# A four-layer attention and feed-forward network on eight cores: a wait among the opening loads, GpSimd sums, bf16 signs, merged value projections

## The chip, the cores and the metric

The kernel runs on all 8 cores of one Trainium2 chip (trn2). The batch of 16 sequences is split: each core computes two sequences and there is no traffic between cores. The metric is the device time in microseconds of the slowest core.

## The reference

Each sequence has 128 tokens of width 256 (`x`) and a context of 128 tokens (`ctx`). Four layers follow each other, each a cross-attention (or in one case a self-attention) and a feed-forward part:

- Layer 0: `W_fc` and ReLU on both the normalised `x` and `ctx`, then 16 heads of attention with `W_q`, `W_k`, `W_v` (width 16); its feed-forward part picks one of 8 small experts for each token by a gate and adds a low-rank update.
- Layer 1: latent attention of 16 heads over a 64-wide compressed context with rotary position parts and a look-back mask; then a normalised self-attention of 16 heads (called `1f` here, with `kv_d_w`, `q_d_w`, `k_u_w`, `q_u_w`, `rope_k_w`, `rope_q_w`) and a mixture of 8 experts (one shared, two of seven chosen).
- Layer 2: attention over the context without weights, then a linear layer with binarised weights.
- Layer 3: 32 heads of width 8 that share 8 key and value groups (`w_q`, `w_k`, `w_v`, `w_o`), then a feed-forward part of 640 with ternary weights, where `w_fc` and `w_proj` are replaced by a sign in {-1, 0, 1} times the mean absolute value, and the activation is the squared ReLU.

Matrices are float32 throughout. The ternary step of the reference reads:

```python
abs_mean = jnp.maximum(jnp.mean(jnp.abs(w)), 1e-05)
thr = 0.7 * abs_mean
q = jnp.where(w > thr, one, jnp.where(w < -thr, -one, jnp.zeros((), dtype=w.dtype)))
```

## The kernel before

Each engine has its own list of steps, written out by hand: `PE_ORDER` for TensorE, `DVE_ORDER` for VectorE, `ACT_ORDER` for ScalarE, `POOL_ORDER` for GpSimd (lines 87 to 165). A step is a name with the sequence (0 or 1) and, for some, a group of heads; for example `('1f rows', 0)`. An engine runs its list strictly in order and each step waits on semaphores for what it reads. The two sequences are interleaved, so that one sequence's products stand beside the other's softmax. TensorE writes into two rings of PSUM buffers, two of 1024 columns (`score_psum`) and four of 512 (`general_psum`); a job waits until its buffer was emptied.

SyncE issues nearly all loads (lines 414 to 439), in this order: first rows `x`, first weight (`fc`, 259 KB), first transposed context, key and query weight of layer 0 (`k0`, `q0`, 256 KB each), second rows, second transposed context, value weight, and then all later weights, some 14 MB. Its only wait in these lines is the one for the stores at the end.

Steps that the change and the prediction name:

- `0 zT`, `0 ref`, `0 sup`, `0 k`, `0 q` (lines 1263 to 1307): the opening. TensorE transposes the normalised rows, multiplies rows and context by `fc`, then by `k0` and `q0`. `WARM` (line 195) puts products with ones ahead of some jobs. `0 s` gives the scores; VectorE's first operation on them is the reduction at line 800.
- Centring. A layer norm's mean subtraction is folded into the weights: TensorE sums a weight over its 256 input rows with a matrix of ones (`mean_of`, line 1183; jobs `prep c sel`, `prep c dq`, `prep c in`, `prep c q`, `prep c fc`) and VectorE subtracts the mean (`centre`, line 784). `ctx mean` does the same for the transposed context.
- `prep 2` (lines 597 and 870) and `prep 2T`: the binarised weight of layer 2. `prep 3`: the ternary weights of layer 3.
- `1 kv` (line 1440) and `3 v` (line 1570): values of the latent attention and of layer 3, both products of the transposed context with 64 columns.
- `1f rows` (line 1506): rows of keys, queries and values of layer 1's self-attention. The weight `up` has blocks of zeros, so that a product over all 128 rows of `qcT` gives keys (rows 64 to 127) and queries (rows 0 to 63).
- `1f s`, `1f t`, `1f av`: scores, transposed exponentials and weighted sums of that attention. VectorE takes the rows' peaks (line 816), GpSimd subtracts them (line 530).
- `3f h` (line 1587), its ReLU on ScalarE (line 735), its square on VectorE (line 1111), `3f out` and `store`: the end.

Of the kernel before, what the change touches and what calls it, by code (L numbers as in the profile page):

```python
# [23 lines left out]
P = 128  # L24
# [18 lines left out]
SLOT = 32  # L43

# [13 lines left out]
W1_NAMES = [("kvc", KB * KVC), ("dq", KB * QC)]  # L58
# [6 lines left out]
W3_NAMES = [("q", KB * WIDTH), ("k", KB * WIDTH), ("v", KB * G3 * HD3), ("o", KB * WIDTH)]  # L65
# [7 lines left out]
def columns(tile, names):  # L73
# [150 lines left out]
def program(nc, A):  # L226
    score, general = Ring(jobs(True), 2), Ring(jobs(False), 4)

    with ExitStack() as ctx:
# [1490 lines left out]
```

## Time and profile before

| | us |
|---|---|
| median of the runs shown | 187.1 |
| all runs shown | 186.96, 187.1, 205.88 |
| the profiled execution's own time | 188.11 |
| span of its slowest core (core 6) | 186.2 |
| spans of the eight cores | 181.8 to 186.2 |
| TensorE busy | 171.3 (92%) |
| VectorE busy | 121.4 (65%) |
| ScalarE busy | 91.2 (49%) |
| GpSimd busy | 63.3 (34%) |

The run of 205.88 us is not compared with the others. Engines are called PE (TensorE matrix products), PEld (its weight loads), DVE (VectorE), ACT (ScalarE), POOL (GpSimd) and SP (SyncE); L12 is line 12 of the kernel. Matrix products are pipelined and their ends modelled, so consecutive pieces overlap a little; the distance between the starts of two groups, or a piece of the chain of waits, is the better price. An f32 matrix product appears as two instructions, a transpose as one.

### The profile page before, as it was taken

The numbers are of one execution on the slowest core, as the hardware profiler recorded it, in microseconds if no ns is written. First come the engines' busy times: TensorE is split into PE (matmuls) and PEld (weight loads), VectorE is DVE, ScalarE is ACT, GpSimd is POOL, SyncE is SP. The second block draws the span as 40 slices with busy tenths as digits, with TensorE's granted clock in tenths as the row PEclk, the third lists the DMA queues.
The fourth block names the chain that finished last, engine by engine and source line by source line (L and its number), as shares of the span: only waits on it lengthen the run. The fifth ranks groups of instructions, "written<-read, shape, count | busy, mean of one in ns | idle before, by whom it ended". The sixth has DMA issues, their size and how long they took to land.

```text
span 186.2 us, 3808 instructions; the slowest of 8 cores (181.8 to 186.2 us)
## 1 busy us (share of the span) xinstructions
PE 171.3 (92%) x1284; PEld 129.7 (70%) x1284; DVE 121.4 (65%) x544; ACT 91.2 (49%) x229; POOL 63.3 (34%) x96
## 2 busy tenths in 40 slices
PE   7399799999799999999988999999998989999894
PEld 7398779867366879594766775455876657696893
DVE  1015829888999999971396726648727697773531
ACT  3023687847454399867234652323315264774230
POOL 4011400216529217090081722200013399882200
PEclk9759999999999999999999999999999999999999
DMA  5999999969930000000000000000000000000001
GB/s 74 260 219 322 222 322 310 308 217 360 328 126 2 0 5 0 0 0 4 0 0 0 5 2 4 0 0 0 0 0 4 2 0 4 0 2 4 0 4 56
DMA packets 5891, 14.73 MB, mean 79 GB/s; under 512 B 2288, under 2 KB 4080, under 8 KB 5360
## 3 DMA queue, kind: packets, MB, share of 16 engines
q1 hardware_dynamic: 5728, 14.41, 26.5%
q8 instruction: 11, 0.18, 0.4%
q10 hardware_dynamic: 144, 0.07, 0.1%
q14 instruction: 8, 0.07, 0.1%
HBM read 14.22 MB, written 0.26 MB: 78 GB/s over the span
## 4 chain that ended last, share of the span: by engine, by line
PE 68%; DVE 17%; POOL 4%; DMA 4%; issue 3%; ACT 2%; SPq 0%; DVEq 0%
PE general_psum L1130 13%; PE score_psum L1145 8%; PE general_psum L1145 7%; PE general_psum L1137 6%; POOL prob_rows L530 4%; PE score_psum L1329 4%; PE general_psum L1496 4%; DMA w<-in_w 4%; PE general_psum L1561 4%; PE general_psum L1416 3%; DVE prob_rows L816 2%; PE general_psum L1389 2%; PE score_psum L1137 2%; PE score_psum L1357 2%; PE score_psum L1179 2%
## 5 line engine op out<-in xcount | busy, mean ns | idle before, releaser
L476 POOL TENSOR_TENSOR rstd<-var_eps,minus_half 128x1 f32<-128x1 f32 (+1 forms) x18 | 10.5, 587 | 72.4 <-DVE var_eps L768 72.3
L1130 PE MATMUL general_psum<-const,prob_rows 128*128 128x128 f32 x194 | 27.0, 277 | 1.5 <-POOL prob_rows L530 1.0
L530 POOL TENSOR_TENSOR prob_rows<-prob_rows,peak 128x512 f32<-128x512 f32 x24 | 24.2, 1040 | 7.3 <-DVE peak L816 7.3
L1130 PEld LDWEIGHTS general_psum<-const,prob_rows 128*128 128x128 f32 x194 | 21.5, 141 | 6.7 <-POOL prob_rows L530 4.2
L816 DVE CUSTOM_DVE_ANT_0 prob_rows<-score_psum,mask 128x128 f32<-128x128 f32 x96 | 20.9, 286 | 2.9 <-PE score_psum L1357 2.6
L655 ACT ACTIVATE probs<-general_psum 128x512 f32<-128x512 f32 x28 | 15.6, 599 | 7.4 <-PE general_psum L1130 6.9
L1145 PE MATMUL score_psum<-wm,zT 128*128 128x512 f32 x32 | 14.4, 592 | 0.0
L562 ACT ACTIVATE big<-general_psum 128x512 f32<-128x512 f32 x16 | 9.2, 594 | 9.0 <-PE general_psum L1130 8.2
L562 ACT ACTIVATE zT<-general_psum 128x256 f32<-128x256 f32 x16 | 6.1, 383 | 13.3 <-PE general_psum L1130 13.1
L538 POOL TENSOR_TENSOR prob_rows<-prob_rows,inverse 128x512 f32<-128x512 f32 x8 | 8.1, 1041 | 13.1 <-DVE inverse L939 13.1
L639 ACT ACTIVATE prob_rows<-prob_rows,peak 128x128 f32<-128x128 f32 x34 | 10.6, 391 | 2.4 <-DVE peak L816 2.4
L816 DVE DVE_READ_ACCUMULATOR2_ANT peak<- 128x1 f32 x130 | 10.8, 83 | 0.0
L1145 PEld LDWEIGHTS score_psum<-wm,zT 128*128 128x128 f32 x32 | 5.8, 190 | 5.8 <-issue 5.7
L1416 PE MATMUL general_psum<-probs,values 128*32 128x128 f32 x256 | 9.0, 276 | 0.1
L653 ACT ACTIVATE probs<-general_psum 128x512 f32<-128x512 f32 (+1 forms) x14 | 7.0, 548 | 2.3 <-PE general_psum L1130 2.2
L1416 PEld LDWEIGHTS general_psum<-probs,values 128*32 128x32 f32 x256 | 7.0, 109 | 1.6 <-issue 1.0
L816 DVE CUSTOM_DVE_ANT_0 prob_rows<-score_psum,causal 128x128 f32<-128x128 f32 x32 | 6.9, 285 | 1.7 <-PE score_psum L1179 1.7
L1329 PE MATMUL score_psum<-kcT,big 128*128 128x128 f32 x64 | 8.0, 278 | 0.0
L1329 PEld LDWEIGHTS score_psum<-kcT,big 128*128 128x128 f32 x64 | 7.5, 192 | 0.6 <-issue 0.6
L1477 PE MATMUL score_psum<-w_query,qcT 96*128 96x512 f32 x16 | 7.7, 604 | 0.0
L1496 PE MATMUL general_psum<-w_out,big 128*128 128x256 f32 x32 | 7.6, 386 | 0.0
L1154 PE MATMUL general_psum<-ones 128*128 128x128 f32 x32 | 6.6, 368 | 1.0 <-POOL ones L462 1.0
(260 smaller groups left out, 373.8 us busy)
## 6 DMA issues: line engine op xcount, KB each, us to landing
wm<-in_wm SPq DMA_DIRECT2D x1, 3072.0 KB, 29.9
w1o<-in_w1o SPq DMA_DIRECT2D x1, 2560.0 KB, 15.4
w1q<-in_w1q SPq DMA_DIRECT2D x1, 1280.0 KB, 11.6
w3f<-in_w3f SPq DMA_DIRECT2D x1, 1280.0 KB, 19.5
w1f<-in_w1f SPq DMA_DIRECT2D x1, 842.0 KB, 19.2
w<-in_w SPq DMA_DIRECT2D x1, 832.0 KB, 21.2
w<-in_w SPq DMA_DIRECT2D x3, 256.0 KB, 7.2
w_query<-in_qr SPq DMA_DIRECT2D x1, 384.0 KB, 15.0
```

What stands on the lines that cost most here:

```text
L476: G.tensor_tensor(rstd[s][:, 0:n], var_eps[s][:, 0:n], minus_half[:, 0:n], ALU.pow).then_inc(power_out[s], 1)
L530: G.tensor_tensor(part, part, spread(top[:, a * 4:a * 4 + 4], P), ALU.subtract).then_inc(rows_lowered[s], 1)
L562: S.activation(out, source(bank), ACT.Copy).then_inc(emptied(*job), 1)
L639: ins = S.activation(rows_p[:, own], rows_p[:, own], ACT.Exp, scale=-1.0, bias=top[:, i:i + 1])
L655: S.activation(probs_of(s, layer, g, a)[:, 0:n], bank[:, 0:n], ACT.Exp, scale=-1.0).then_inc(emptied(*job), 1)
L816: ins = V.tensor_tensor_reduce(out=out[:, own], in0=bank[:, own], in1=mask[:, :], scale=scale, scalar=worst, op0=ALU.add, op1=ALU.min, acc ...
L1130: ins = T.transpose(bank[:, b * P:b * P + P], source[:, b * P:b * P + P], ident)
L1137: ins = T.matmul(bank[:, m * P:m * P + P], w[:, b * cols + m * P:b * cols + m * P + P], actT[:, b * P:b * P + P], start=(b == 0), stop=(b ...
L1145: ins = T.matmul(out, actT[:, b * P:b * P + P], w[:, b * cols + at:b * cols + at + wide], start=(b == 0), stop=(b == n - 1))
L1329: ins = T.matmul(bank[:, i * P:(i + 1) * P], big[s][:, h * P:h * P + P], kcT[s][:, :], start=True, stop=True)
L1416: ins = T.matmul(bank[SLOT * row:SLOT * (row + 1), at * P:(at + 1) * P], values[s][:, v * SLOT:(v + 1) * SLOT], held[:, i * P:i * P + P], ...
L1496: ins = T.matmul(bank[:, 0:WIDTH], big[s][:, at:at + P], w_out[:, pair * WIDTH:(pair + 1) * WIDTH], start=(pair == 0), stop=(pair == H1 // ...
```

## The change

SyncE waits, after the first three loads, until `fc` has landed; then it issues the second sequence's rows and context ahead of `k0` and `q0`. Nothing else of its order is changed. GpSimd adds the two halves of what is summed in `prep c in`, `prep c q` and `ctx mean`, so that TensorE has one product with ones where it had two. The signs of `fc` of layer 3 are written as bf16 into a tile of their own and summed as bf16. `3 v` is gone: its weight stands beside the latent one in `w1`, and `1 kv` gives both; layer 3's values and keys get places of their own, in tiles that are free by then (`w0`, `w1q`). The weight `up` loses its zeros and `1f rows` multiplies each half of the rows by itself. `3f h` is handed on in two pieces. `1f route` is split into two steps, `mask1` shares `above`, `w2f` shares `fc`'s place. The four lists are written anew (two thirds of the lines differ a little) and five warming products are added.

```diff
-W1_NAMES = [("kvc", KB * KVC), ("dq", KB * QC)]
+W1_NAMES = [("kvcv", KB * 2 * KVC), ("dq", KB * QC)]
...
-W1F_NAMES = [("ln1", KB), ("ln2", KB), ("first", KB * 2 * P), ("up", 3 * P + WIDTH), ("o", KB * WIDTH),
+W1F_NAMES = [("ln1", KB), ("ln2", KB), ("first", KB * 2 * P), ("up", P + WIDTH), ("o", KB * WIDTH),
...
 PE_ORDER = [
...
+    ('1 out', 1, 1), ('1f s', 0), ('1f zT', 1), ('prep 2T',), ('1f kq', 1), ('1f rows', 1), ('1f t', 0, 0),
+    ('1f t', 0, 1), ('1f qk', 1), ('1f av', 0, 0), ('1f s', 1), ('1f ao', 0, 0), ('prep c fc',), ('1f o', 0),
+    ('1f t', 1, 0), ('1f out', 0), ('1f t', 1, 1), ('1f h', 0), ('1f av', 1, 0), ('1f router', 0), ('1f ao', 1, 0),
...
-WARM = {('0 zT', 0): 9, ('0 ref', 0): 1, ('0 k', 0): 3, ('1 zT', 0): 2, ('2 s', 1, 0): 1, ('3 s', 0, 0): 2,
-        ('3 s', 1, 0): 2, ('3f zT', 1): 1}
+WARM = {('0 zT', 0): 9, ('0 ref', 0): 1, ('0 k', 0): 4, ('1 zT', 0): 2, ('1 qc', 0): 1, ('0f mod', 1): 2,
+        ('1 qc', 1): 1, ('2 s', 1, 0): 1, ('3 s', 0, 0): 2, ('3 s', 1, 0): 2, ('3f zT', 1): 1}
...
             sp.dma_start(x_in[0][:, :], A["x"][0]).then_inc(x_loaded[0], 16)
-            for name, at in (("fc", AT_FC), ("k0", AT_K), ("q0", AT_Q)):
-                sp.dma_start(w0[:, at], A["w0"][:, at]).then_inc(loaded[name], 16)
-                if name == "fc":
-                    sp.dma_start(cxT[0][:, :], A["ctxT"][0]).then_inc(cxT_loaded[0], 16)
+            sp.dma_start(w0[:, AT_FC], A["w0"][:, AT_FC]).then_inc(loaded["fc"], 16)
+            sp.dma_start(cxT[0][:, :], A["ctxT"][0]).then_inc(cxT_loaded[0], 16)
+            sp.wait_ge(loaded["fc"], 16)
             sp.dma_start(x_in[1][:, :], A["x"][1]).then_inc(x_loaded[1], 16)
             sp.dma_start(cxT[1][:, :], A["ctxT"][1]).then_inc(cxT_loaded[1], 16)
+            for name, at in (("k0", AT_K), ("q0", AT_Q)):
+                sp.dma_start(w0[:, at], A["w0"][:, at]).then_inc(loaded[name], 16)
...
+                elif name == "prep c q":
+                    for t in range(STREAMS):
+                        moved(pool, "0 k", t)
+                    pool.wait_ge(loaded["w3"], 16)
+                    G.tensor_tensor(q_sum, W3["q"][:, 0:WIDTH], W3["q"][:, WIDTH:2 * WIDTH], ALU.add).then_inc(q_added, 1)
+                elif name == "ctx mean":
+                    for t in range(STREAMS):
+                        moved(pool, "0 v", t)
+                    pool.wait_ge(cxT_loaded[s], 16)
+                    G.tensor_tensor(ctx_sum[s], cxT[s][:, 0:P], cxT[s][:, P:2 * P], ALU.add).then_inc(ctx_added[s], 1)
...
                 elif name == "prep c q":
-                    pe.wait_ge(loaded["w3"], 16)
-                    mean_of((name,), W3["q"])
+                    pe.wait_ge(q_added, 1)
+                    mean_of((name,), q_sum, 1)
                 elif name == "prep c fc":
                     pe.wait_ge(w3f_ready, 1)
-                    mean_of((name,), W3F["fc"])
+                    pe.wait_ge(memsets_done, 1)
+                    mean_of((name,), signs[:, :], lhs=ones_signs)
...
-                    done(rows_out(bank[:, 0:KVC], cxT[s], W1["kvc"], KVC), name, s)
+                    done(rows_out(bank[:, 0:2 * KVC], cxT[s], W1["kvcv"], 2 * KVC), name, s)
...
-                    T.matmul(bank[:, 0:3 * P], qcT[s][:, :], W1F["up"][:, 0:3 * P], start=True, stop=True)
-                    rows_out(bank[:, 3 * P:4 * P], zT[s], W1F["first"], 2 * P, at=P)
-                    done(T.matmul(bank[:, 512:512 + WIDTH], qcT[s][:, :], W1F["up"][:, 3 * P:3 * P + WIDTH], start=True, stop=True), name, s)
+                    T.matmul(bank[:, 0:2 * P], qcT[s][LATENT:P, :], W1F["up"][LATENT:P, 0:2 * P], start=True, stop=True)
+                    T.matmul(bank[:, 512:512 + P], qcT[s][0:LATENT, :], W1F["up"][0:LATENT, 0:P], start=True, stop=True)
+                    T.matmul(bank[:, 512 + 2 * P:1024], qcT[s][0:LATENT, :], W1F["up"][0:LATENT, P:P + WIDTH], start=True, stop=True)
+                    done(rows_out(bank[:, 512 + P:512 + 2 * P], zT[s], W1F["first"], 2 * P, at=P), name, s)
...
-                elif name == "3 v":
-                    bank = warmed(name, s)
-                    pe.wait_ge(loaded["w3"], 16)
-                    vacant(name, s)
-                    done(rows_out(bank[:, 0:G3 * HD3], cxT[s], W3["v"], G3 * HD3), name, s)
...
+                        if m == FIRST_HIDDEN - 1:
+                            ins.then_inc(first_hidden[s], 1)
```

In the lists before, `prep c q` and `prep c fc` stood around `1f kq` and `1f rows` of sequence 1, `prep 2T` stood behind `1f zT` of sequence 0, and `prep 2` stood ahead of `0 av` in ScalarE's list.

## Rows read from the trace of the kernel before

**Rows 1.** The page: busy us of each engine, share of the span, instructions.
```profile
PE 171.3 (92%) x1284; PEld 129.7 (70%) x1284; DVE 121.4 (65%) x544; ACT 91.2 (49%) x229; POOL 63.3 (34%) x96
```

**Rows 2.** The list of cores: span and mean granted TensorE clock.
```profile
core 1: 181.8 us, clock 1.000
...
core 4: 184.1 us, clock 1.000
...
core 6: 186.2 us, clock 0.982
core 7: 183.1 us, clock 1.000
```

**Rows 3.** Core 6, start: timeline (start us, us), and one window (length, busy, PEclk).
```profile
8.38 2.04 PE L1137 MATMUL general_psum<-zT,w 128*128 128x128 f32 x8 [2.10 <-DMA w<-in_w]
...
10.00:15.00 5.00, 5.00 (x28) 5.00 (x28) 1.00 (x4) 1.14 (x4) 1.28 (x2) 0.58 0.98 230
...
17.62 1.22 DVE L800 TENSOR_REDUCE peak<-score_psum 128x8 f32<-128x1024 f32 x1 [1.17 <-PE score_psum L1179]
```

**Rows 4.** Core 1, start: timeline of TensorE and of VectorE.
```profile
9.11 1.16 PE L1137 MATMUL general_psum<-tB,w 128*128 128x128 f32 x8
...
13.17 1.22 DVE L800 TENSOR_REDUCE peak<-score_psum 128x8 f32<-128x1024 f32 x1 [1.17 <-PE score_psum L1179]
```

**Rows 5.** Core 4, start: timeline of VectorE.
```profile
15.46 1.22 DVE L800 TENSOR_REDUCE peak<-score_psum 128x8 f32<-128x1024 f32 x1 [1.17 <-PE score_psum L1179]
```

**Rows 6.** DMA issues, first weight on cores 7, 1, 0 (last: us to landing); SP timeline.
```profile
w<-in_w SPq DMA_DIRECT2D x1, 259.0 KB, 3.6
...
w<-in_w SPq DMA_DIRECT2D x1, 259.0 KB, 4.9
...
w<-in_w SPq DMA_DIRECT2D x1, 259.0 KB, 7.5
...
1.17 0.42 SPq L417 DMA_DIRECT2D w<-in_w  x1
```

**Rows 7.** Waits of ScalarE on core 7 (us in total, times, longest).
```profile
ACT w2f L601 <- DMA w2f_rows<-in_w2f: 2.6, 1, 2.6
```

**Rows 8.** Windows of core 6: length, busy PE PEld DVE ACT POOL, PEclk, DMA.
```profile
45.00:57.00 12.00, 10.32 (x56) 6.24 (x55) 11.24 (x43) 6.58 (x15) 6.17 (x12) 1.00 0.65 222
57.00:92.00 35.00, 34.95 (x223) 26.05 (x225) 26.09 (x106) 23.91 (x62) 13.27 (x14) 1.00 0.00 1
92.00:108.00 16.00, 14.53 (x131) 10.76 (x132) 13.06 (x78) 7.04 (x17) 8.77 (x9) 1.00 0.01 2
```

**Rows 9.** Core 6, the chain that ended last (start us, us, what).
```profile
85.13 0.84 PE score_psum L1511 x2
85.97 0.44 PE score_psum L1145 x4
86.41 0.43 PE score_psum L1513 x2
...
151.88 1.07 PE score_psum L1357 x8
...
179.27 4.33 PE general_psum L1145 x20
```

**Rows 10.** Core 6, timeline of TensorE: `prep c fc`, then `3 v`.
```profile
96.88 2.40 PE L1190 MATMUL score_psum<-w3f,ones 128*128 128x512 f32 x8
...
106.78 0.56 PE L1145 MATMUL general_psum<-w,cxT 128*128 128x64 f32 x4
```

**Rows 11.** Core 6, timeline of VectorE and GpSimd.
```profile
5.15 0.41 DVE L773 TENSOR_SCALAR z<-x_in,mean_var,rstd 128x256 f32<-128x256 f32 x1 [0.74 <-POOL rstd L476]
...
94.28 4.03 POOL L530 TENSOR_TENSOR prob_rows<-prob_rows,peak 128x512 f32<-128x512 f32 x4 [0.17 <-DVE peak L816]
...
96.65 0.69 DVE L788 SCALAR_TENSOR_TENSOR w<-general_psum,w 128x512 f32<-128x512 f32 x1
97.25 1.20 DVE L773 TENSOR_SCALAR z<-x,mean_var,rstd 128x256 f32<-128x256 f32 x1
```

More of the change, by code:

```diff
@@ L43 @@
 SLOT = 32
+FIRST_HIDDEN = 3
 GROUP = 8
@@ L136 @@
     ('0 zT', 0), ('0 sup', 0), ('0 ref', 0), ('0 q', 0), ('0 sup', 1), ('0 ref rows', 0), ('0 zT', 1), ('0 v', 0),
[17 rows of a table removed]
[17 rows of a table added]
 ]
 POOL_ORDER = [
-    ('0 ask', 0), ('0 ask', 1), ('0 z', 0), ('0 ref rows', 0), ('prep sel',), ('0f ask', 0), ('0 z', 1),
-    ('0 ref rows', 1), ('1 ask', 0), ('0f ask', 1), ('masks', 1), ('1 ask', 1), ('masks', 0), ('1 p', 0, 0),
[5 rows of a table removed]
+    ('0 ask', 0), ('0 ask', 1), ('0 z', 0), ('prep sel',), ('0 ref rows', 0), ('0f ask', 0), ('0 z', 1),
+    ('0 ref rows', 1), ('1 ask', 0), ('ctx mean', 0), ('0f ask', 1), ('masks', 0), ('1 ask', 1), ('masks', 1),
[6 rows of a table added]
 ]
@@ L258, in program @@
         W3, W3F = columns(w3, W3_NAMES), columns(w3f, W3F_NAMES)
+        w2f = W0["fc"]
         w_query = sb("w_query", H1 * P)
@@ L278, in program @@
         values, values1 = sb_each("values", H0 * SLOT), sb_each("values1", KVC)
+        values3 = [W0["q"][:, s * G3 * SLOT:(s + 1) * G3 * SLOT] for s in range(STREAMS)]
+        keys3 = [w1q[:, s * KB * HPG * P:(s + 1) * KB * HPG * P] for s in range(STREAMS)]
+        signs, ones_signs = sb("signs", KB * FF3, BF16), sb("ones_signs", P, BF16)
         qcT, kcT = sb_each("qcT", P), sb_each("kcT", P)
@@ L291, in program @@
         above, below = sb_each("above", P), sb_each("below", P)
-        mask1, mask2, mask3 = (sb_each(n, P) for n in ("mask1", "mask2", "mask3"))
+        mask2, mask3 = (sb_each(n, P) for n in ("mask2", "mask3"))
+        mask1 = above
+        in_sum, q_sum = W0["k"][:, 0:WIDTH], W0["k"][:, WIDTH:2 * WIDTH]
+        ctx_sum = [W0["v"][:, s * P:(s + 1) * P] for s in range(STREAMS)]
         prob_rows, probs = sb_each("prob_rows", 2 * GROUP * P), sb_each("probs", 4 * 4 * P)
@@ L495, in _ @@
                     ins.then_inc(sel_ready, 1)
+                elif name == "prep c in":
+                    for t in range(STREAMS):
+                        moved(pool, "0 k", t)
+                    pool.wait_ge(in_scaled, 1)
+                    first = W1F["first"]
+                    G.tensor_tensor(in_sum, first[:, 0:WIDTH], first[:, WIDTH:2 * WIDTH], ALU.add).then_inc(in_added, 1)
+                elif name == "prep c q":
+                    for t in range(STREAMS):
+                        moved(pool, "0 k", t)
+                    pool.wait_ge(loaded["w3"], 16)
+                    G.tensor_tensor(q_sum, W3["q"][:, 0:WIDTH], W3["q"][:, WIDTH:2 * WIDTH], ALU.add).then_inc(q_added, 1)
+                elif name == "ctx mean":
+                    for t in range(STREAMS):
+                        moved(pool, "0 v", t)
+                    pool.wait_ge(cxT_loaded[s], 16)
+                    G.tensor_tensor(ctx_sum[s], cxT[s][:, 0:P], cxT[s][:, P:2 * P], ALU.add).then_inc(ctx_added[s], 1)
                 elif name == "0 z":
@@ L1406, in _ @@
                             if g == 2 * pair and a == 0:
-                                moved(pe, {"0": "0 v", "1f": "1f qk", "3": "3 v"}[layer], s)
+                                moved(pe, {"0": "0 v", "1f": "1f qk", "3": "1 kv"}[layer], s)
                                 vacant(name, s, pair)
-                            held = probs_of(s, layer, g, a)
+                            held, weights = probs_of(s, layer, g, a), (values3 if layer == "3" else values)[s]
                             for i in range(4):
@@ L1415, in _ @@
                                     v, at, row = small_head(g, n), n % 4 // 2 * 2 + g, n // 4 * 2 + n % 2
[L1416 removed]
+                                ins = T.matmul(bank[SLOT * row:SLOT * (row + 1), at * P:(at + 1) * P], weights[:, v * SLOT:(v + 1) * SLOT],
                                                held[:, i * P:i * P + P], start=True, stop=True)
@@ L1591, in _ @@
                     vacant(name, s)
-                    done(blocks_out(bank, W3F["fc"], FF3, zT[s], FB3), name, s)
+                    for m in range(FB3):
+                        for b in range(KB):
+                            ins = T.matmul(bank[:, hidden_at(m):hidden_at(m) + P], W3F["fc"][:, b * FF3 + m * P:b * FF3 + m * P + P], zT[s][:, b * P:b * P + P],
+                                           start=(b == 0), stop=(b == KB - 1))
+                        if m == FIRST_HIDDEN - 1:
+                            ins.then_inc(first_hidden[s], 1)
+                    done(ins, name, s)
                 elif name == "3f out":
@@ L1597, in _ @@
                     vacant(name, s)
-                    done(rows_out(bank[:, 0:WIDTH], big[s][:, 1024:1024 + FF3], W3F["proj"], WIDTH, FB3), name, s)
+                    for b in range(FB3):
+                        if b == FIRST_HIDDEN:
+                            pe.wait_ge(relu_squared[s], 2)
+                        ins = T.matmul(bank[:, 0:WIDTH], big[s][:, 1024 + b * P:1024 + b * P + P], W3F["proj"][:, b * WIDTH:(b + 1) * WIDTH],
+                                       start=(b == 0), stop=(b == FB3 - 1))
+                    done(ins, name, s)
 OF_STREAM = [("x", (P, WIDTH), F32), ("ctx", (P, WIDTH), F32), ("ctxT", (P, WIDTH), F32), ]
```

95 lines of the change are left out of this document (59 added, 36 removed), and 107 rows, old and new, of tables (ACT_ORDER, DVE_ORDER, PE_ORDER, POOL_ORDER).

## The prediction

> **What bounds the kernel now.** I read the page first. The span is 186.2 us on the slowest core [rows 2], and TensorE is busy 92% of it [rows 1]. The profiled execution's own time is 188.1 us, so 1.9 us lie around the span; I make the sum against 188.1. It stands 1.0 us above the median of the runs shown, 187.1, and I come back to that below.
>
> Next the list of cores. They run the same program, yet core 1 needs 181.8 us, core 4 184.1 and core 6 186.2 [rows 2]. The reader should ask where 4.4 us arise, so I went to the timeline of the start on each. On core 6 the first products with the first weight (step `0 ref`) begin at 8.38 us, after 2.10 us idle for that weight's DMA, and eight of them last 2.04 us. From 10 to 15 us the granted clock is 0.58, and sequence 0's first score reduction on VectorE begins at 17.62 [rows 3]. On core 1 nothing waits for a weight: `0 k` begins at 9.11 and that reduction at 13.17 [rows 4]. The difference, 17.62 - 13.17 = 4.45, is the difference of the spans (4.4). Span less reduction start is 168.6 us on both, and on core 4 too (184.1 - 15.46) [rows 2, 5]. So whatever delays the start on the slowest core reaches the end in full. Behind the start, the chain of waits is mostly TensorE; the windows show where it isn't. From 57 to 92 us TensorE is busy 34.95 of 35; from 45 to 57 it is VectorE that is full (11.24 of 12, TensorE 10.32); from 92 to 108 both are loaded (14.53 and 13.06 of 16) [rows 8].
>
> **SyncE's wait.** Before, seven transfers of the opening are issued without a pause, and the 259 KB of the first weight land 3.6 us after issue on core 7, 4.9 on core 1 and 7.5 on core 0 [rows 6]. With issue at 1.17 that is 4.8, 6.1 and 8.7 us. The change holds back four issues (second rows, second transposed context, key weight, query weight) and, behind them in SP's queue, every later weight, until the first has landed. No run shows the weight with less beside it; I take 5.6 us, between the two early cores' 4.8 and 6.1.
>
> What is late next is the key weight `k0`. It is now third behind the wait, each issue takes 0.42 us and a short gap [rows 6], so it is issued about 1.0 us after the first weight lands. Its own landing I bound by the same three rows, 3.6 and 7.5, and take core 1's 4.9: 5.6 + 1.0 + 4.9 = 11.5 us. Core 1 wants it at 9.11 [rows 4], so that core loses 2.4 us, and I add 0.4 for a clock that falls in the idle time (nothing to 0.9, which is what eight cold products lose, 2.04 against the 1.16 of core 1's `0 k` row [rows 3, 4]). Its reduction begins at 13.17 + 2.8 = 16.0. Core 4, whose reduction begins at 15.46 [rows 5], reaches its keys late enough not to wait. The slowest core then starts its reduction at 16.0 instead of 17.62: a gain of 1.6 us, with ends 2.1 (only core 4's 15.46 left) and a loss of 1.1 (first weight at 6.1, `k0` after 7.5: 14.6, 5.5 behind core 1's 9.11, so 18.7).
>
> A row shows 3.6 us as the quickest landing of such a weight. The Trainium skill (DMA: Bandwidth & Descriptors, Anatomy of one DMA) puts a transfer at about 2.0 us fixed plus its bytes over 436 GB/s, and its Rules for kernel authors advise to issue early and wait late, which speaks against splitting the opening; by its figures the 512 KB from the second rows to `k0` would be there some 3.2 us after issue, an estimate of 9.8 us, and the sum would be 183.6. The early cores' landings here lie above the page's formula, so I stay with rows.
>
> Behind SP's wait the later weights shift by some 1 to 2 us while the compute starts earlier. The first to matter is `w2f`: on core 7 ScalarE already waits 2.6 us for it [rows 7], while that core started like core 1 and ends 1.3 us later (183.1 against 181.8, [rows 2]), so 1.3 us of such a wait are covered. The change puts that step (`prep 2`) two steps later in ScalarE's order, behind `0 av` and `1 kv`. It can cost only cores that start early, which have 2 us in hand against the slowest; I count nothing, at most 1.5.
>
> **TensorE's work.** From the chain's rows, TensorE takes 0.44 us for four instructions of 128 columns (two f32 products) and 0.43 for two of 256 (one) [rows 9].
> - `ctx mean`: GpSimd adds the halves, one product stays of two: 0.22 each. One lies under VectorE's stretch before 57, so 0.2 counts.
> - `prep c q`: one product of 256 columns, 0.4. `prep c in` halves too, but moves from under VectorE's stretch into TensorE's: its 0.4 saved is no gain and 0.4 is added.
> - `prep c fc` on bf16 signs: eight instructions begin at 96.88 and last 2.40 [rows 10]. No row has a bf16 product. Half the instructions at the same pace would be 1.1; nothing saved is the other end. As the pace may rise as well I take 0.8 left, 1.4 saved.
> - `3 v` merged into `1 kv`: four instructions of 64 columns last 0.56 with their overlap [rows 10]; I price them at 0.4, a little under the 0.44 of four with 128. Two such jobs go, and `1 kv` grows from 64 to 128 columns, 0.44: 0.7 saved.
> - `1f rows`: 0.84 + 0.44 + 0.43 = 1.71 now. The zero halves go, and products on rows 64 to 127 can run beside those on rows 0 to 63: eight instructions on 32 rows each, 512 columns, take 1.07 in all, about a third of their serial time [rows 9]. 256 columns beside 384 leave about 1.1: 0.6 saved, twice, 1.2; nothing if they don't overlap.
> - Warm-ups: five more, at 0.22 [rows 9] 1.1 us; each is ahead of a job that waits for a copy or a weight. I count 0.1, at most 1.1.
>
> Sum of work off the stretches behind 57 us: 0.2 + 0.4 - 0.4 + 1.4 + 0.7 + 1.2 - 0.1 = 3.4 us, the upper end. Not all is on the path. From 57 to 92: `ctx mean` 0.2, `1f rows` 0.6, `prep 2T` (four transposes of 128 columns) moved behind the stretch 0.4, `prep c in` -0.4: 0.8. From 92 to 108 the path is VectorE: ranks, `prep c q`'s centring of 0.69, `1f z` of 1.20, then the rotation [rows 11]. The centring leaves the path, 0.7, and the transposes and weighted sums of sequence 0 now stand ahead of sequence 1's keys, worth 0.3: 1.0. From 108 on TensorE is full again; it loses 0.8 of `3 v` and has done some of its work earlier, but takes in `prep c q` and `prep c fc` and waits for GpSimd's subtractions of sequence 1 (four in 4.03 us [rows 11]); net 0.6. Together 2.4, with ends 0.8 (only the first stretch) and 3.4.
>
> **Edits at nothing.** `3f h` in two pieces: in the chain, `3f out` of both sequences is one unbroken piece of TensorE, 4.33 us from 179.27 [rows 9]; it waits for no squaring, as each sequence's is covered by the other's products. If that cover were short, the split would be worth some 0.4. GpSimd's four sums: a two-operand operation on 512 columns takes 1.0 us (four in 4.03 [rows 11]); two sums have 256 columns and two 128, so 1.5 us in all at that pace and 4 at most, in stretches where GpSimd waits for work. Queued behind them are `0f ask`, `1 ask` and `1 p`, wanted later. The merged values' two small extra ScalarE copies fit in its idle time before `0 t` and `1 zT`. The mask's own buffer, the keys' new buffer, the split of `1f route` and the order of `3f z` move no bound.
>
> The sum: 188.1 - 1.6 - 2.4 = 184.1 us. The start term fixes the slowest core by the key weight instead of by an unlucky first weight, so the profiled execution's extra 1.0 us isn't carried over: against the median it is a gain of 3.0 us, 1.6%.
>
> **Rivals.**
> - TensorE bounds throughout, and `k0` is in time: 188.1 - 2.1 - 3.4 = 182.6 us. For it: 92% busy. Against it: the VectorE stretches.
> - `k0` lands as late as core 0's first weight, and the wait only changes its place: 188.1 + 1.1 - 2.4 = 186.8. For it: the latencies of 7.5.
> - SyncE's wait doesn't hasten the first weight, since the neighbours' traffic is what slows it: 188.1 - 2.4 = 185.7. Against it: within one execution the cores differ by 3.9 us though all carry the same load.
> - GpSimd's sums slow VectorE where VectorE bounds. `1f z` took 1.20 us while GpSimd ran its subtractions, the same operation at the start 0.41 [rows 11]. Two thirds lost of up to 4 us, of which at most 1.6 lies where VectorE is full: 185.7. The Trainium skill (GPSIMD Engine Reference, Specifications) says the two share their SBUF interfaces; by that the trace agrees.
> - Slower than before: the weights behind SP's wait. If `w2f` lands so late that ScalarE waits more than 1.3 + 4.0 = 5.3 us, everything behind `prep 2` is late and the gain is gone; at 7 us it is 188.1 + 1.7 = 189.8. Core 7's 2.6 plus a shift of 2 is 4.6, less what the later place gives.
>
> **Chances.** Forecast 0.38; TensorE throughout 0.30; late `k0` 0.11; no hastening 0.08; GpSimd against VectorE 0.09; slower 0.04. The range of 181.8 to 186.9 leaves out the better end of the second and the last case. About 2% is what a measurement of this kernel can tell from no change, 183.4 here: most of the second case and a third of the first lie below it, 0.38. The slower side, above 190.8, has 0.02; the rest, 0.60, is within.
>
> **What would show it.** The first weight by 6 us on all cores and `0 ref` straight behind its copy; an idle TensorE before `0 k` with the key weight's DMA as releaser; spread of the spans under 2 us; span less first reduction near 166.2 instead of 168.6; `1f rows` near 1.1 us and `prep c fc` under 1.1; no wait before `3f out`. The forecast is wrong if `0 k` never waits (then lower), or if VectorE's stretches lengthen by GpSimd's sums.

## The result, and the profile after

The changed kernel takes 193.85 us (median of four executions) beside 187.64 us of the kernel before on the same chip: ratio 1.031, 95% interval [1.026, 1.036]. It is slower, and the forecast of 184.1 us (181.8 to 186.9) missed by 9.8 us and on the wrong side. (One execution in several, whatever the kernel, is disturbed on one die by a much lower clock; one of the four here is, without which the median is 193.5 us, and the ratios and the whole table of experiments leave such executions out, while the medians quoted in the expectations include them.)

The page's busy line of the changed kernel, to be held against [rows 1], and its shares of the chain of waits:

```profile
PE 170.2 (88%) x1278; PEld 129.6 (67%) x1278; DVE 122.3 (64%) x546; ACT 91.6 (48%) x233; POOL 65.9 (34%) x101
...
PE 49%; DVE 19%; POOL 15%; DMA 7%; issue 6%; ACT 2%; SPq 1%; POOLq 0%; DVEq 0%
PE general_psum L1182 10%; DMA w<-in_w 7%; PE score_psum L1197 6%; POOL prob_rows L566 5%; DVE prob_rows L858 5%; PE general_psum L1189 5%; PE general_psum L1618 4%; PE general_psum L1472 3%; PE general_psum L1197 3%; PE score_psum L1385 3%; PE score_psum L1646 2%; PE score_psum L1413 2%; PE general_psum L1659 2%; POOL prob_rows L574 2%; PE general_psum L1552 2%
```

TensorE's work has indeed become less (170.2 us against 171.3), but the span has grown by 6.2 us, and 7% of the chain is now a weight's DMA. The list of cores says where to look:

```profile
core 1: 191.0 us, clock 0.973
core 2: 188.3 us, clock 0.991
...
core 6: 182.7 us, clock 1.000
core 7: 192.4 us, clock 0.973
```

The spread is 9.7 us, where it was 4.4 [rows 2] and I had foreseen under 2. The timeline of the start of core 7, the slowest: first SyncE's issues, then TensorE's work (start, duration, what ran, and in brackets the idle time ahead of it with its releaser).

```profile
1.63 0.43 SPq L435 DMA_DIRECT2D cxT<-in_ctxT  x1
6.90 0.33 SPq L437 DMA_DIRECT2D x_in<-in_x  x1
7.27 0.43 SPq L438 DMA_DIRECT2D cxT<-in_ctxT  x1
7.74 0.90 SPq L440 DMA_DIRECT2D w<-in_w  x2
```

```profile
7.02 1.13 PE L1189 MATMUL general_psum<-zT,w 128*128 128x128 f32 x8 [0.25 <-DMA w<-in_w]
7.98 1.06 PE L1189 MATMUL general_psum<-cxT,w 128*128 128x128 f32 x8
8.88 1.06 PE L1206 MATMUL general_psum<-ones 128*128 128x128 f32 x8
14.85 2.05 PE L1189 MATMUL general_psum<-tB,w 128*128 128x128 f32 x8 [4.91 <-DMA w<-in_w]
16.69 1.91 PE L1189 MATMUL general_psum<-tA,w 128*128 128x128 f32 x8
18.39 1.92 PE L1189 MATMUL general_psum<-cxT,w 128*128 128x128 f32 x8
20.24 1.18 PE L1231 MATMUL score_psum<-big,zT 32*128 32x256 f32 x16
```

The first weight is there by 7 us on every core: `0 ref` starts at 6.17 to 7.02, where core 6 started it at 8.38 before [rows 3] and core 0 at 8.79. That part of the change does what it says. But `k0` is issued only at 7.74 and TensorE waits 4.91 us for it. Behind the pause each group of eight products takes 1.9 to 2.05 us instead of 1.06 to 1.16: the windows give a clock of 0.50 from 15 to 20 us, which is the lower level (1.2 GHz). Sequence 0's first score reduction starts at 21.46 us, against 17.62 on the slowest core of before [rows 3]: 3.84 us lost.

```profile
15.00:20.00 5.00, 5.00 (x24) 5.00 (x24) 1.36 (x4) 0.63 (x2) 1.05 (x3) 0.50 0.94 218
...
68.00:73.00 5.00, 5.00 (x29) 4.95 (x30) 2.20 (x13) 0.75 (x2) 0.50 (x1) 0.66 0.01 3
```

(Columns of a window: its length, then busy us and instructions of TensorE, its weight loads, VectorE, ScalarE and GpSimd, then the granted clock, DMA share and GB/s.) The second line shows a clock that falls again. Span less first reduction is 170.9 us on core 7 (168.6 before); the loss is around 68 us. TensorE there, and GpSimd:

```profile
64.27 1.88 PE L1533 MATMUL score_psum<-w_query,qcT 96*128 96x512 f32 x4
67.87 0.58 PE L1242 MATMUL general_psum<-w,ones 128*128 128x128 f32 x2 [1.71 <-POOL w L531]
68.24 3.54 PE L1385 MATMUL score_psum<-kcT,big 128*128 128x128 f32 x16
...
72.92 1.95 PE L1385 MATMUL score_psum<-kcT,big 128*128 128x128 f32 x16
```

```profile
59.83 0.18 POOL L543 CAST seg_f<-seg_i 128x1 f32<-128x1 int32 x1
...
61.21 1.25 POOL L546 TENSOR_SCALAR mask<-keep_i 128x128 f32<-128x128 uint8 x1
62.52 1.90 POOL L547 TENSOR_SCALAR mask<-pad_i 128x128 f32<-128x128 int32 x1
...
66.68 0.72 POOL L521 TENSOR_TENSOR w<-w1f 128x256 f32<-128x256 f32 x1
67.36 0.45 POOL L531 TENSOR_TENSOR w<-cxT 128x128 f32<-128x128 f32 x1
```

TensorE stands 1.71 us before `ctx mean` 1 because GpSimd's sum for it (L531, only 0.45 us long) is queued behind eight operations of `masks` 1 and the sum of `prep c in`. After that pause `1 s` 0 0 takes 3.54 us, while the same sixteen instructions of `1 s` 0 1 take 1.95. On cores 0, 1, 5 and 7 it is so (3.04 to 3.54 us; span less first reduction 170.6 to 170.9); on cores 2, 3, 4 and 6 the pause is as long, but the group takes 1.95 us (clock 1.00 around it on core 2) and that difference is 168.8 to 169.3.

### The profile page after: what moved, and what is told of

Its sections match the earlier page's. It is cut to its first block, busy times and chain, and to the rows that moved or that the text cites. A ratio compares the mean times of both kernels' runs of the same rounds, so it can differ in the third digit from the quotient of the medians.

```text
span 192.4 us, 3811 instructions; the slowest of 8 cores (182.7 to 192.4 us)
## 1 busy us (share of the span) xinstructions
PE 170.2 (88%) x1278; PEld 129.6 (67%) x1278; DVE 122.3 (64%) x546; ACT 91.6 (48%) x233; POOL 65.9 (34%) x101
## 4 chain that ended last, share of the span: by engine, by line
PE 49%; DVE 19%; POOL 15%; DMA 7%; issue 6%; ACT 2%; SPq 1%; POOLq 0%; DVEq 0%
PE general_psum L1182 10%; DMA w<-in_w 7%; PE score_psum L1197 6%; POOL prob_rows L566 5%; DVE prob_rows L858 5%; PE general_psum L1189 5%; PE general_psum L1618 4%; PE general_psum L1472 3%; PE general_psum L1197 3%; PE score_psum L1385 3%; PE score_psum L1646 2%; PE score_psum L1413 2%; PE general_psum L1659 2%; POOL prob_rows L574 2%; PE general_psum L1552 2%
## 5 line engine op out<-in xcount | busy, mean ns | idle before, releaser
L858 DVE CUSTOM_DVE_ANT_0 prob_rows<-score_psum,mask 128x128 f32<-128x128 f32 x64 | 13.8, 288 | 2.8 <-PE score_psum L1413 2.6
L1385 PE MATMUL score_psum<-kcT,big 128*128 128x128 f32 x64 | 9.5, 312 | 0.0
L1385 PEld LDWEIGHTS score_psum<-kcT,big 128*128 128x128 f32 x64 | 9.2, 226 | 0.4 <-issue 0.4
L1206 PE MATMUL general_psum<-ones 128*128 128x128 f32 x42 | 8.3, 348 | 1.0 <-POOL ones L481 1.0
L858 DVE CUSTOM_DVE_ANT_0 prob_rows<-score_psum,above 128x128 f32<-128x128 f32 x32 | 7.1, 286 | 3.2 <-PE score_psum L1385 3.1
L1206 PEld LDWEIGHTS general_psum<-ones 128*128 128x128 f32 x42 | 7.6, 259 | 1.1 <-POOL ones L481 1.0
## 6 DMA issues: line engine op xcount, KB each, us to landing
w<-in_w SPq DMA_DIRECT2D x1, 768.0 KB, 18.7
w_query<-in_qr SPq DMA_DIRECT2D x1, 384.0 KB, 14.9
```

The lines of the kernel that those rows point to most:

```text
L858: ins = V.tensor_tensor_reduce(out=out[:, own], in0=bank[:, own], in1=mask[:, :], scale=scale, scalar=worst, op0=ALU.add, op1=ALU.min, acc ...
L1206: T.matmul(bank[:, 0:P], ones[:, :], ones[:, :], start=True, stop=True)
L1385: ins = T.matmul(bank[:, i * P:(i + 1) * P], big[s][:, h * P:h * P + P], kcT[s][:, :], start=True, stop=True)
```

## Experiments

Theory: the loss is two waits, each with a stretch of low clock behind it. (1) `k0` behind SyncE's wait. (2) GpSimd's sum of the second context behind the masks. Rivals: the new order of transfers makes `k0` late by itself; the new orders on VectorE and TensorE cost the middle; GpSimd's work slows VectorE.

All in one table. The first eight experiments ran on one chip, e9 to e12 on another, each beside the kernel before. The times are medians of two executions for e2, three or four for the changed kernel, e1, e3, e5 and e8, and five to eleven for the rest. "Slowest" and "fastest" are the medians, over the executions of a kernel, of its slowest and its fastest core's span; "rest" is span less first reduction in the profiled execution, over the eight cores.

| kernel | us | ratio to before [95%] | slowest | fastest | rest |
|---|---|---|---|---|---|
| before | 187.0 | | 185.1 | 181.8 | 168.4-169.9 |
| changed | 193.5 | 1.031 [1.026, 1.036] | 191.7 | 182.7 | 168.8-170.9 |
| e1_old_issue | 188.9 | 1.012 [0.993, 1.030] | 187.1 | 182.6 | 169.3-171.0 |
| e2_only_wait | 192.0 | 1.029 [1.014, 1.043] | 190.2 | 184.1 | (disturbed) |
| e3_sums_first | 189.8 | 1.016 [1.006, 1.027] | 187.9 | 181.3 | 167.6-168.1 |
| e4_both | 186.7 | 1.000 [0.996, 1.004] | 184.9 | 181.1 | 167.9-168.2 |
| e5_no_wait | 189.5 | 1.012 [1.007, 1.018] | 187.7 | 182.6 | 169.0-171.2 |
| e6_keys_ahead | 187.2 | 1.001 [0.998, 1.005] | 185.4 | 182.6 | 168.9-171.0 |
| e7_old_vector_order | 187.2 | 0.999 [0.995, 1.002] | 185.4 | 180.9 | 167.7-168.3 |
| e8_warm | 191.2 | 1.022 [1.017, 1.026] | 189.3 | 183.1 | 169.0-169.6 |
| e9_keys_sums | 185.1 | 0.989 [0.986, 0.992] | 183.3 | 181.0 | 167.7-168.1 |
| e10_before_keys | 189.5 | 1.014 [1.009, 1.019] | 187.7 | 181.9 | 168.6-171.3 |
| e11_all | 184.8 | 0.987 [0.983, 0.991] | 183.0 | 181.2 | 167.7-168.1 |
| e12_fc_later | 185.9 | 0.993 [0.990, 0.995] | 184.1 | 181.7 | 168.1-170.2 |

**e1_old_issue**: the changed kernel with the seven issues of before, in their old order and without the wait.

```diff
-            sp.dma_start(w0[:, AT_FC], A["w0"][:, AT_FC]).then_inc(loaded["fc"], 16)
-            sp.dma_start(cxT[0][:, :], A["ctxT"][0]).then_inc(cxT_loaded[0], 16)
-            sp.wait_ge(loaded["fc"], 16)
+            for name, at in (("fc", AT_FC), ("k0", AT_K), ("q0", AT_Q)):
+                sp.dma_start(w0[:, at], A["w0"][:, at]).then_inc(loaded[name], 16)
+                if name == "fc":
+                    sp.dma_start(cxT[0][:, :], A["ctxT"][0]).then_inc(cxT_loaded[0], 16)
             sp.dma_start(x_in[1][:, :], A["x"][1]).then_inc(x_loaded[1], 16)
             sp.dma_start(cxT[1][:, :], A["ctxT"][1]).then_inc(cxT_loaded[1], 16)
-            for name, at in (("k0", AT_K), ("q0", AT_Q)):
-                sp.dma_start(w0[:, at], A["w0"][:, at]).then_inc(loaded[name], 16)
```

> The changed kernel with SyncE's issue order of before and no wait in it; all else as changed. Theory A (the opening: the key weight, issued behind the wait, lands 4 to 5 us too late) expects the first score reduction of the slowest core back at 15 to 18 us and 186 to 189 us in all, against 193.9 with the wait. Theory B (the loss sits in the middle, where TensorE waits for GpSimd's sum of sequence 1's context and then runs at a low clock) expects 192 us or more, since the middle is untouched: span less first reduction stays at 169 to 171 us instead of 168.6. Both can hold; then this kernel is 1 to 2 us slower than before.

Measured 188.9 us (187.6 to 190.1): some 4.6 us of the loss are SyncE's part. The first reductions lie at 13.2 to 17.6 us again, and TensorE still waits 1.7 us ahead of `ctx mean` 1, with `1 s` 0 0 at 3.2 to 3.5 us on six cores. Both theories hold in part.

**e2_only_wait**: the kernel before with the changed kernel's SyncE block and nothing else (the diff of e1 read backwards). It takes 192.0 us, and its slowest core lies 5.1 us above that of before; in the profiled execution TensorE waits up to 4.57 us for `k0` (core 0). So the wait in this place costs about as much in the old kernel, as theory A had it.

> The kernel before with nothing but the wait and the new issue order of SyncE. Theory A expects 190 to 193 us (before 187.6 plus the 3 to 5 us by which the first reduction is late on the slowest core), with TensorE idle 3 to 5 us before the key product on the slowest core. Theory B expects 187 to 188 us. The forecast's own start term expected 186.0.

**e3_sums_first**: the changed kernel, GpSimd's order alone.

```diff
-    ('0 ref rows', 1), ('1 ask', 0), ('ctx mean', 0), ('0f ask', 1), ('masks', 0), ('1 ask', 1), ('masks', 1),
-    ('prep c in',), ('ctx mean', 1), ('prep c q',), ('1 p', 0, 0), ('1 p', 0, 1), ('1 p', 1, 0), ('1 p', 1, 1),
+    ('0 ref rows', 1), ('1 ask', 0), ('ctx mean', 0), ('0f ask', 1), ('masks', 0), ('1 ask', 1), ('ctx mean', 1),
+    ('prep c in',), ('masks', 1), ('prep c q',), ('1 p', 0, 0), ('1 p', 0, 1), ('1 p', 1, 0), ('1 p', 1, 1),
```

> The changed kernel with two of GpSimd's steps moved: the sums of sequence 1's context and of the first weight of the self-attention stand ahead of the masks of sequence 1 instead of behind them. Theory B expects no idle TensorE before that mean, no low clock in the scores behind it, and 190 to 192 us: 1.7 us less by the wait, up to 1.7 more where the clock fell. A theory that the middle loses by the sums themselves (GpSimd taking VectorE's memory port) expects no gain: 193 to 194.

Measured 189.8 us. TensorE now goes through this place without a wait or a slow group, on every core alike; core 7:

```profile
64.57 0.39 PE L1242 MATMUL general_psum<-w,ones 128*128 128x128 f32 x2
64.83 2.02 PE L1385 MATMUL score_psum<-kcT,big 128*128 128x128 f32 x16
```

The rest falls from 170.9 to 168.1 us on that core: fault (2) is worth 2.8 us where the clock fell and 1.2 where it held.

**e4_both**: e1 and e3 together.

> Both together: SyncE's issue order of before, and the two sums ahead of the masks. If A and B are the whole loss and add up, the time is 184 to 187 us, and span less first reduction is near 167.5 us or below. If the sum is still above 187.6, a third loss is left in the middle.

186.7 us, no different from the kernel before (1.000 [0.996, 1.004]). Without its two faults the change is worth 0.6 us in the rest (168.0 against 168.6), not the 2.4 forecast, and that is too little to show in the time. Singly the two repairs gave 4.6 and 3.7 us, together they give 6.8. I put the surplus down to the opening's scatter from execution to execution: nothing of the opening was edited in e3, and yet in its profiled execution the slowest core has the first reduction at 19.84 us, the changed kernel's at 21.46.

**e5_no_wait**: the changed kernel with one line less; the second sequence's rows stay ahead of `k0`. It tells the wait from the order.

```diff
-            sp.wait_ge(loaded["fc"], 16)
```

> The changed kernel with SyncE's wait taken out and its new order of issues kept. Theory A (the wait makes `k0` late: it is issued after the first weight has landed, at 4.6 to 6.9 us, and lands up to 7 us later): `k0` is now issued some 2 us earlier than the second rows allowed before, `0 k` starts at 13.5 us or before on every core, the slowest first reduction falls from 21.5 to about 18 us, time about 190 us; the 1.7 us wait for the sum and the slow `1 s` 0 0 remain. Theory B (the order alone makes `k0` late, as the second rows ahead of it take the bandwidth): `0 k` waits for `k0` up to 4 us still and the time stays at 193 us.

189.5 us, within the scatter of e1: the order alone costs nothing that shows, `0 k` waits for no DMA (it starts at 9.39 to 13.35 us), and the wait does the damage.

**e6_keys_ahead**: the wait stays, but `k0` and `q0` go ahead of it.

```diff
+            for name, at in (("k0", AT_K), ("q0", AT_Q)):
+                sp.dma_start(w0[:, at], A["w0"][:, at]).then_inc(loaded[name], 16)
             sp.wait_ge(loaded["fc"], 16)
             sp.dma_start(x_in[1][:, :], A["x"][1]).then_inc(x_loaded[1], 16)
             sp.dma_start(cxT[1][:, :], A["ctxT"][1]).then_inc(cxT_loaded[1], 16)
-            for name, at in (("k0", AT_K), ("q0", AT_Q)):
-                sp.dma_start(w0[:, at], A["w0"][:, at]).then_inc(loaded[name], 16)
```

> The changed kernel with `k0` and `q0` issued ahead of SyncE's wait and the second sequence's rows behind it. Theory A (what costs is `k0` behind the wait): `0 k` never waits for its weight by more than 1 us; but the second rows land later, and VectorE's order has `0 z` 1 ahead of `0 k` 0, so the first reduction is at 18 to 19 us, time about 190 us. Theory B (what costs is the stretch of two landings one after the other, whatever goes second): the late second rows hold VectorE as `k0` held TensorE, first reduction at 21 us on the slowest core, time 193 us.

Better than either theory: 187.2 us with fault (2) still in it, no different from the kernel before. `0 ref` starts at 6.14 to 7.02 us and `0 k` at 9.06 to 9.82 on all eight cores, the first reduction at 13.1 to 14.9. The hastening of the first weight is real, and for it the second sequence's 256 KB and what follows them have to be held back, not the key weight.

**e7_old_vector_order**: e4, and on VectorE `0 k` 0 ahead of `0 z` 1 as before.

```diff
-    ('0 ask', 0), ('0 z', 0), ('0 ask', 1), ('0 z', 1), ('0 k', 0), ('0 s', 0, 0), ('0 s', 0, 1), ('0 k', 1),
+    ('0 ask', 0), ('0 z', 0), ('0 ask', 1), ('0 k', 0), ('0 z', 1), ('0 s', 0, 0), ('0 s', 0, 1), ('0 k', 1),
```

> The changed kernel with SyncE's old issues, the sum of the second context ahead of the masks on GpSimd, and VectorE's eviction of `0 k` 0 ahead of `0 z` 1 as in the kernel before. Theory (VectorE held `0 k` 0 behind the second rows, 1.2 us in the opening of e4_both): from `0 k` to the first reduction 4.1 us again in place of 5.3, span less first reduction still 166.8, time 185.8 us (185.3 to 186.5), 0.6% under the kernel before. Rival (the two orders cost the same, the 1.2 us were of the landings): 187.0 as e4_both.

No difference from e4 (187.2 us), so the theory fell, and it rested on a misreading: the 5.3 us were taken to the reduction of the second half of the scores. To the first it is 4.3 us in e4_both already (13.36 to 17.65 on core 0), and the rest is 168.0, not 166.8. With SyncE's old order the second rows are in time for VectorE.

**e8_warm**: the changed kernel with eight products more ahead of `ctx mean` 1, in the time in which TensorE waits for GpSimd; their results are overwritten.

```diff
                 elif name == "ctx mean":
+                    if s == 1:
+                        free(pe, name, s)
+                        for _ in range(8):
+                            T.matmul(bank_of((name, s))[:, 0:P], ones[:, :], ones[:, :], start=True, stop=True)
                     pe.wait_ge(ctx_added[s], 1)
```

> The changed kernel with eight more products on TensorE (their results are overwritten) while it waits for GpSimd's sum of the second context. Theory (the wait costs 1.7 us by itself and 1.6 us more by the lower clock behind it on some cores): the wait stays, `1 s` 0 0 takes 1.95 us on all cores, span less first reduction 169 us on all cores, time about 192.2 us. Rival (`1 s` 0 0 is slow for another reason, the transposes or the banks): it still takes 3.5 us on four cores, time 193.9 us.

```profile
64.63 1.95 PE L1279 MATMUL general_psum<-ones 128*128 128x128 f32 x16
66.52 0.49 PE L1242 MATMUL general_psum<-w,ones 128*128 128x128 f32 x2
66.84 1.95 PE L1389 MATMUL score_psum<-kcT,big 128*128 128x128 f32 x16
```

```profile
68.00:73.00 5.00, 5.00 (x46) 4.71 (x46) 3.79 (x29) 3.73 (x11) 0.00 (x0) 1.00 0.02 5
```

These are core 7 and its window from 68 to 73 us, where the granted clock now reads 1.00 instead of 0.66. `1 s` 0 0 takes 1.95 us on every core and the rest is 169.0 to 169.6. The mean itself starts no earlier (46.4 us behind the first reduction, as in the changed kernel). So the slow group was the clock, brought on by the idle time, and the price of fault (2) splits into some 1.3 us for the wait and 1.6 us for the clock behind it (170.9 in the changed kernel, 169.3 here, 168.0 in e3). The opening of e8 is the changed kernel's, so its 191.2 us stay above before.

**e9_keys_sums** and **e11_all**: e6 and e3 together (the diffs above); e11 has in addition `0 k` 0 ahead of `0 z` 1 on VectorE.

> The changed kernel with `k0` and `q0` ahead of SyncE's wait (as e6_keys_ahead) and the sum of the second context ahead of the masks (as e3_sums_first). Theory (the two faults are independent and each repair keeps its worth): span less first reduction 168.0 us on all cores, the fastest core's span 181.1 us and the slowest core's some 2.8 us more as in e6_keys_ahead, 183.9 us, time 185.7 us, 0.7% under the kernel before. Rival (without the wait of 1.7 us what is late in the opening shows elsewhere): 187 us, no different from e6_keys_ahead and e4_both.

> As e9_keys_sums, and VectorE evicts `0 k` 0 ahead of `0 z` 1 as in the kernel before. Theory (in e6_keys_ahead `0 k` 0 stood about 1 us behind the second rows on cores 0, 4 and 6: 5.0 us from `0 k` to the first reduction instead of 4.1): 4.1 us on all cores, slowest core's span about 183 us, time 184.9 us. Rival (the second rows are wanted right behind anyway): as e9_keys_sums.

185.1 and 184.8 us: both beat both kernels, e11 by 1.3% against before, interval [0.983, 0.991]. e9's theory held (rest 168.0, slowest core 183.3). The list of cores of e11:

```profile
core 2: 181.2 us, clock 1.000
core 3: 183.0 us, clock 1.000
core 4: 181.3 us, clock 1.000
core 5: 183.4 us, clock 1.000
core 6: 181.7 us, clock 1.000
core 7: 183.4 us, clock 1.000
```

Most of the gain is in the opening: the slowest core's span is 2.1 us lower than before, the fastest's 0.6, as is the rest. In e9 the late second rows hold VectorE on some cores (core 0: 5.2 us from `0 k` to the first reduction); e11's order makes it 4.1, as expected, but what decides there is `0 ref` and `0 sup`: on cores 3, 5 and 7 their groups of eight run at half the pace of the others (2.08 and 1.91 us on core 7, `0 k` at 11.23; 1.16 and 1.06 on core 1, `0 k` at 9.34), so the medians hardly differ. Why they do isn't shown: the granted clock of core 7 reads 1.00 from 6 to 12 us.

**e10_before_keys**: the same wait, placed as in e6, in the kernel before.

> The kernel before with one edit: SyncE waits for the first weight between `q0` and the second sequence's rows, so that it keeps the hastening of the first weight, and `k0` does not wait. Theory A (a wait in that place hastens the first weight and costs nothing): `0 ref` starts by 7 us on every core, `0 k` by 10 us, span less first reduction stays 168.6 us, slowest core's span 183.9 us, time 185.8 us. Theory B (what is won for the first weight is paid by the transfers behind it): a later stage waits for its weight, span less first reduction above 169.5 us, time 187 us or more.

The opening is as good (first reduction at 13.1 to 15.2), yet the kernel isn't faster: its executions lie at 186.5, 188.8, 189.5, 189.6 and 190.9 us. That is wide, and by the two fastest alone it would be level with before, so only "not faster" is firm. Theory A's 185.8 fell, and theory B's mechanism is there. Waits by engine on core 7, ScalarE's and TensorE's (us in total, times, longest):

```profile
ACT w2f L602 <- DMA w2f_rows<-in_w2f: 3.7, 1, 3.7
```

```profile
PE general_psum L1131 <- ACT narrow_out L563: 2.9, 2, 2.6
```

ScalarE stands at `prep 2` for `w2f` 3.7 us, and behind it in its order wait the copy of `narrow_out` and, for that, TensorE 2.6 us; the rest is 171.3 us on this core, against 168.6 on cores 0, 4 and 6, where ScalarE waits 0.5 to 0.8; the cores between them fall in line (3.1 to 3.4 us and 170.7 to 170.8, 1.6 to 1.7 us and 169.3 to 169.4). In the changed kernel ScalarE has `prep 2` two steps later, and there the wait is 1.4 us at most in e11 and 1.8 on core 5 of e9, with no loss (rest 168.0). I read from this pair that the changed kernel's later `prep 2` is what makes a wait on SyncE affordable; the move alone wasn't tried.

**e12_fc_later**: e11 with `prep c fc` two tasks later on TensorE, behind `1f t` 1 0, to take away the 1.37 us wait ahead of its bf16 products.

```diff
-    ('1f t', 0, 1), ('1f qk', 1), ('1f av', 0, 0), ('1f s', 1), ('1f ao', 0, 0), ('prep c fc',), ('1f o', 0),
-    ('1f t', 1, 0), ('1f out', 0), ('1f t', 1, 1), ('1f h', 0), ('1f av', 1, 0), ('1f router', 0), ('1f ao', 1, 0),
+    ('1f t', 0, 1), ('1f qk', 1), ('1f av', 0, 0), ('1f s', 1), ('1f ao', 0, 0), ('1f o', 0),
+    ('1f t', 1, 0), ('prep c fc',), ('1f out', 0), ('1f t', 1, 1), ('1f h', 0), ('1f av', 1, 0), ('1f router', 0), ('1f ao', 1, 0),
```

> As e11_all, and on TensorE `prep c fc` stands two tasks later, behind `1f t` 1 0. Theory (in e4_both the bf16 products waited 1.37 us for a bank that VectorE still read, idle time that ate what their shorter duration gave): the wait shrinks below 0.5 us, span less first reduction 167.3 us instead of 168.0, time 184.3 us. Rival (VectorE itself is the bound there and whatever comes next waits for it): the wait goes to `1f t` 1 0 or `1f o` 0, same time as e11_all.

```profile
98.38 0.66 PE L1182 MATMUL general_psum<-const,narrow_out 128*128 128x128 f32 x4
100.94 0.44 PE L1182 MATMUL general_psum<-const,big 128*128 128x128 f32 x2 [1.91 <-DVE big L880]
101.22 1.75 PE L1182 MATMUL general_psum<-const,prob_rows 128*128 128x128 f32 x8
102.76 1.27 PE L1242 MATMUL score_psum<-signs,ones_signs 128*128 128x512 bf16 x4
```

(TensorE on core 5.) The rival held for the wait: it went to `1f o` 0 and grew to 1.91 us. On cores 0, 1, 5 and 6 the clock fell behind it (0.56 from 101 to 104 us on core 5, eight transposes in 1.75 us; on core 3 they take 1.04), and the kernel is 1.1 us slower than e11. VectorE is the bound at that place: what TensorE had next waited for it in both orders.

## Why the prediction was wrong, step by step

The sum was made of an opening and a rest, and both missed: in the profiled execution the first reduction is at 21.46 us instead of 16.0, and span less first reduction 170.9 instead of 166.2, together the 10.1 us between 184.1 and that execution's 194.2.

**SyncE's wait, the first weight: the hastening held, its size was 1.3 us too good.** It was put at 5.6 us; SyncE goes on at 4.57 to 6.90 us, 6.90 on the slowest core.

**"Its own landing ... take core 1's 4.9": this step failed.** I named the bounds, 3.6 and 7.5, and took a value nearer the quick one. On core 7 it was 14.85 - 7.74 = 7.1 us; on the other six cores that waited it was 4.3 to 6.1, so the bounds were right. Issue 0.84 us behind the wait was right (1.0). The step was also wrong in kind: it was one value for eight cores, when the slowest core sets the time. With eight draws from 3.6 to 7.5, the slowest has the late end as a matter of course, and so the rival "late `k0`" (0.11) was the likely case. The Trainium skill (DMA: Bandwidth & Descriptors, Anatomy of one DMA) would have had `k0` there at 9.8 us, an estimate from a fit of single DMAs that GpSimd issues; on core 7 it is 5 us later, and even the quickest waiting core (6) has it 4.3 us after its own issue, so the measurement decides against that figure here. The rule of the Trainium skill (DMA: Bandwidth & Descriptors, Rules for kernel authors) to issue a DMA early and wait for it late held for `k0`: e5 and e6, where it is issued at 3.1 and 2.1 us, show no wait for it.

**"0.4 for a clock that falls": failed.** The pause of 4.91 us lowered the clock for three groups of eight, not one. From `0 k` to the reduction it took 21.46 - 14.85 = 6.6 us instead of core 1's 4.06 [rows 4]: 2.5 us. The four terms make the whole miss of the opening: 1.3 - 0.2 + 2.2 + 2.1 = 5.4 us, from 16.0 to 21.46, beyond even the 18.7 of my worse end, as that end carried the late landing but no clock (5.5 us behind core 1's 9.11, added to 13.17).

**"Edits at nothing ... GpSimd's four sums": failed.** I looked at what is queued behind the sums and not at what they are queued behind. The sums are short (0.45 to 0.72 us) and GpSimd does wait for work, but not in the stretch where `ctx mean` 1 wants its sum: there `masks` 1 lies in front, after a normalization that GpSimd gets only at 59.3 us. Price 1.3 us, and 1.6 more by the clock (e3, e8): a term that was put at nothing. With the 1.8 us missing in the middle, below, that is the whole 4.7 us by which the rest missed.

**The middle, 2.4 us: 0.6 measured (e4, rest 168.0 for 168.6).** Its prices were mostly fair. `prep c fc` occupies 0.54 us until the next group starts (forecast 0.8 left of 2.40). `1f rows` went from 1.71 to 1.50 us, not to 1.1: the pieces on 64 rows overlap less than I took from the products on 32 rows. TensorE is busy 168.6 us in e4 against 171.3 [rows 1]: 2.7 us of work are gone. The step that failed is "Not all is on the path": I let 2.4 of 3.4 through. In fact idle time took its place. On core 0, between `1 s` 0 0 and the last of the experts' gate and up products, TensorE's waits sum to 3.66 us in e4 and 1.70 before, the longest these, ahead of `prep c fc` (most of its saving is thus given back) and of `1f rows` 1:

```profile
104.86 0.70 PE L1241 MATMUL score_psum<-signs,ones_signs 128*128 128x512 bf16 x4 [1.37 <-DVE peak L857]
```

```profile
96.02 0.45 PE L1566 MATMUL score_psum<-w1f,qcT 64*128 64x256 f32 x1 [0.62 <-DVE peak L857]
```

In e12, the one other order tried, VectorE is still what TensorE waits for there. The stretch from the first reduction to `1 s` 0 0 is 0.6 us longer (45.0 for 44.4 on core 0): TensorE's waits in it sum to 4.8 us on core 0 of e4 and 3.0 before. The largest new ones are 1.12 us for `onehot` (0.17 before) and 0.66 for `qcT`; which of the moved tasks does it wasn't tried apart.

**`w2f` behind SyncE's wait: "I count nothing" held** for the changed kernel, where no core's ScalarE waits for it in `prep 2`. The mechanism of that rival (0.04) is real: e10 shows it in the kernel without the later place.

**GpSimd slowing VectorE** was not what cost time: e3 keeps all the sums and its rest lies below that of before. The neighbourhood may have cost the other way. In the changed kernel two mask operations took 1.25 and 1.90 us (core 7, VectorE busy 4.83 us of 5 from 58 to 63); in e3, where they run later, they took 0.65 and 0.66, but there the mask operation ahead of them took 2.01 us instead of 0.73, and all eight together are no shorter (7.2 us against 6.9). So it seems to be the time at which an operation runs that sets its length. The Trainium skill (GPSIMD Engine Reference, Specifications) says that the SBUF interfaces are shared with VectorE, and the trace agrees. At 0.65 us each the two would have left the queue ahead of the sum 1.8 us shorter, an estimate, about TensorE's whole wait of 1.71; no run tried that.

**`3f out`:** no wait ahead of it, as said.

## What to carry to other kernels

A wait on a DMA-issuing queue delays everything behind it by the landing of the awaited transfer plus a full landing of its own; put it behind the last transfer that the next step wants, ahead only of what is not yet wanted (e6 against the changed kernel: the same wait with `k0` and `q0` ahead of it, 187.2 instead of 193.5 us). e10 is the warning: what lies behind the wait must really not be wanted soon, and there `w2f` was. On several cores, price a landing at the slow end of its rows, because the slowest core sets the time, and add the clock behind every pause of TensorE. When an engine takes over a small piece of work, ask first what stands ahead of that piece in the engine's order, and let the taken-over piece go before work that nobody wants yet.

## What the runs showed that was not expected

- A pause of 1.71 us on TensorE cost some 1.6 us more by the lower clock behind it, on four cores of eight in the same execution; eight products of no use in the pause took the second part away (e8).
- Holding back the second sequence's 256 KB, and what follows them, until the first weight had landed narrowed its arrival over the cores: `0 ref` from 6.29-8.79 us to 6.14-7.02 (e6), whether `k0` and `q0` (512 KB) went ahead of the wait or behind it. Over the profiled executions the last core starts it at 8.0 to 8.8 us in the five kernels without the wait and at 6.8 to 7.5 in the nine with it.
- The same GpSimd operation on 128x128 took 0.65 to 1.90 us within one kernel family, by when it ran; the bf16 signs of `prep c fc`, 1280 columns in four instructions, cost TensorE 0.54 us to the next group, where eight f32 instructions for the same sums had taken 2.40 [rows 10].
